# A ring of four slot-row buffers, and expert tables behind the shared activations, in a fused mixture-of-experts block

## What was changed

The buffer of slot rows has four parts instead of two, each with a semaphore of its own. SyncE loads the first four tiles' rows together; the load for tile t waits until tile t - 4 has been transposed and read. GpSimd gathers the first second weights when all four loads have landed. On VectorE the ten shared activations of the last batch stand ahead of the tables (which expert a tile has, which rows a mixed tile gathers) instead of behind them.

```diff
+NXS = 4
-    XS = sb("slot_rows", [P, 2, ROW])
+    XS = sb("slot_rows", [P, NXS, ROW])
 # sync
-        for t in range(2):
-            sp.dma_start(XS[:, t, :], tiles[:, ORDER[t], :]).then_inc(xs[t], 16)
+        for t in range(NXS):
+            sp.dma_start(XS[:, t, :], tiles[:, ORDER[t], :]).then_inc(s_xs[t], 16)
         sp.wait_ge(s_base, B)
         sp.dma_start(out_v[:, B - 1, :, :], BASE[:, :, :]).then_inc(s_out_stored, 16)
-        for t in range(2, NTILES):
-            sp.wait_ge(s_xt_done, t - 1)
-            sp.wait_ge(s_w_done, t - 1)
-            sp.dma_start(XS[:, t % 2, :], tiles[:, ORDER[t], :]).then_inc(xs[t % 2], 16)
+        for t in range(NXS, NTILES):
+            sp.wait_ge(s_xt_done, t - NXS + 1)
+            sp.wait_ge(s_w_done, t - NXS + 1)
+            sp.dma_start(XS[:, t % NXS, :], tiles[:, ORDER[t], :]).then_inc(s_xs[t % NXS], 16)
 # gpsimd
         pool.wait_ge(s_gi, 1)
         pool.wait_ge(s_down_done, B)
-        pool.wait_ge(s_xs_a, 16)
-        pool.wait_ge(s_xs_b, 16)
+        for i in range(NXS):
+            pool.wait_ge(s_xs[i], 16)
         for m in range(2):
             second_weights(m)
 # vector
         v.tensor_copy(SLI[:, :], SLF[:, :]).then_inc(s_sl_done, 1)
 
+        for c in range(NSH * IC):
+            shared_act(M, c)
+
         v.tensor_tensor(CMO[:, :, :], IOJ[:, 0:E, :], CFO[:, 1, :].unsqueeze(1).to_broadcast([P, E, E]),
                         ALU.is_ge).then_inc(s_r_ejo, 1)
...
             k += 1 + (ORDER[t] < NMIX)
-        for c in range(NSH * IC):
-            shared_act(M, c)
 # tensor
         def slot_x(t, p):
-            pe.wait_ge(xs[p], 16 * (t // 2 + 1))
+            pe.wait_ge(s_xs[t % NXS], 16 * (t // NXS + 1))
             pe.wait_ge(s_xst_done, t)
             for cc in range(CC):
-                last = nc.tensor.transpose(psX[:, cc * P:(cc + 1) * P], XS[:, p, cc * P:(cc + 1) * P], IDENT[:, :])
+                last = nc.tensor.transpose(psX[:, cc * P:(cc + 1) * P], XS[:, t % NXS, cc * P:(cc + 1) * P], IDENT[:, :])
```

More of the change, by code:

```diff
@@ L176, in build @@
     s_rows_done = sem("rows_done")
-    s_xs_a = sem("xs_a")
-    s_xs_b = sem("xs_b")
+    s_xs = [sem("slot_rows_%d" % i) for i in range(NXS)]
     s_xt_done = sem("xt_done")
@@ L383, in _ @@
         tiles = slots.rearrange("(j p) c -> p j c", p=P)
-        xs = (s_xs_a, s_xs_b)
-        for t in range(2):
-            sp.dma_start(XS[:, t, :], tiles[:, ORDER[t], :]).then_inc(xs[t], 16)
+        for t in range(NXS):
+            sp.dma_start(XS[:, t, :], tiles[:, ORDER[t], :]).then_inc(s_xs[t], 16)
         sp.wait_ge(s_base, B)
         sp.dma_start(out_v[:, B - 1, :, :], BASE[:, :, :]).then_inc(s_out_stored, 16)
-        for t in range(2, NTILES):
-            sp.wait_ge(s_xt_done, t - 1)
-            sp.wait_ge(s_w_done, t - 1)
-            sp.dma_start(XS[:, t % 2, :], tiles[:, ORDER[t], :]).then_inc(xs[t % 2], 16)
+        for t in range(NXS, NTILES):
+            sp.wait_ge(s_xt_done, t - NXS + 1)
+            sp.wait_ge(s_w_done, t - NXS + 1)
+            sp.dma_start(XS[:, t % NXS, :], tiles[:, ORDER[t], :]).then_inc(s_xs[t % NXS], 16)
     @block.gpsimd
@@ L1037, in _, with weights @@
             k += 1 + (ORDER[t] < NMIX)
-        for c in range(NSH * IC):
-            shared_act(M, c)
[L1042 to L1047, removed]
+        def weights(t):
+            i, j = t % NXS, ORDER[t]
+            dve.wait_ge(s_xs[i], 16 * (t // NXS + 1))
+            v.tensor_scalar(WM[:, t:t + 1], XS[:, i, C:C + 1], EJV[:, j:j + 1], XS[:, i, C + 2:C + 3], ALU.is_equal,
                             ALU.mult).then_inc(s_w0_done, 1)
-            v.tensor_copy(TK[:, t:t + 1], XS[:, p, C + 3:C + 4]).then_inc(s_tk_done, 1)
+            v.tensor_copy(TK[:, t:t + 1], XS[:, i, C + 3:C + 4]).then_inc(s_tk_done, 1)
             dve.wait_ge(s_w0_done, t + 1)
-            v.tensor_tensor(WT[:, t:t + 1], WM[:, t:t + 1], XS[:, p, C + 1:C + 2], ALU.add).then_inc(s_w_done, 1)
+            v.tensor_tensor(WT[:, t:t + 1], WM[:, t:t + 1], XS[:, i, C + 1:C + 2], ALU.add).then_inc(s_w_done, 1)
         def gate_up(t, p):
@@ L1077, in _ @@
         for t in range(NTILES):
-            weights(t, t % 2)
+            weights(t)
             gate_up(t, t % 2)
@@ L1199, in _ @@
         for t, ps in ((0, psI), (1, psR)):
-            pe.wait_ge((s_xs_a, s_xs_b)[t], 16)
+            pe.wait_ge(s_xs[t], 16)
             for cc in range(CC):
```

## The computation

```python
scores = sigmoid(xt @ w_router.T)                  # 1024 x 8
topk_w, topk_i = top_k(scores, 2)
topk_w = topk_w / sum(topk_w)
comb[t, topk_i[t]] += topk_w[t]
out = sum_e comb[t, e] * ((silu(xt @ wg[e].T) * (xt @ wu[e].T)) @ wd[e].T)
out = out + sum_j (silu(xt @ sg[j].T) * (xt @ su[j].T)) @ sd[j].T
return x1 + out
```

## Baseline

| | before |
|---|---|
| median of 3 runs | 363.44 us (360.45 to 366.21) |
| the profiled execution: its own time | 362.34 us |
| its span in the profile | 360.4 us |
| TensorE matmuls busy | 297.7 us (83%) |
| VectorE busy | 186.5 us (52%) |
| ScalarE busy | 122.0 us (34%) |
| GpSimd busy | 75.5 us (21%) |
| 20 loads of slot rows, median from issue to landing | 2.2 us |

### Profiler output for the unedited kernel

One profiled execution on the slowest core, in us unless ns is written; L12 is line 12 of the kernel. 1 busy time (PEld: TensorE's weight loads), 2 busy tenths in 40 slices (PEclk: granted clock), 3 DMA queues, 4 the chain that ended last, 5 costly groups with the idle time before them and its releaser, 6 DMA issues. The chain is left out here.

```text
span 360.4 us, 4231 instructions
## 1 busy us (share of the span) xinstructions
PE 297.7 (83%) x1336; PEld 218.1 (61%) x1336; DVE 186.5 (52%) x448; ACT 122.0 (34%) x224; POOL 75.5 (21%) x91
## 2 busy tenths in 40 slices
PE   0363969898989898959992999979699999999980
PEld 0242858776878687748861665445456566677660
DVE  5989889988999899695201021212111322122210
ACT  6043736664666466102020122111112112121210
POOL 5815000000000000047520022214132323311311
PEclk9995899999999999998998799989999999999997
DMA  8999910000000003994258012453633132331121
GB/s 242 440 335 412 429 73 0 0 31 0 0 0 29 1 0 113 382 385 173 96 169 350 1 31 44 98 184 60 230 44 44 31 44 35 56 44 31 15 29 15
DMA packets 14993, 42.30 MB, mean 117 GB/s; under 512 B 1664, under 2 KB 12160, under 8 KB 13184
## 3 DMA queue, kind: packets, MB, share of 16 engines
q1 hardware_dynamic: 10032, 28.80, 22.0%
q0 software_dynamic: 4800, 13.14, 14.9%
q10 hardware_dynamic: 144, 0.14, 0.3%
HBM read 32.96 MB, written 9.12 MB: 117 GB/s over the span
## 5 line engine op out<-in xcount | busy, mean ns | idle before, releaser
L1135 PE MATMUL ps<-sb_x_t,sb_weights 128*128 128x256 f32 x320 | 73.2, 386 | 10.2 <-DVE sb_shared_act L824 10.2
L1228 PE MATMUL ps<-sb_weights,sb_slot_x_t 128*128 x192 | 74.6, 539 | 0.3 <-ACT sb_slot_x_t L680 0.3
L1135 PEld LDWEIGHTS ps<-sb_x_t,sb_weights 128*128 128x128 f32 x320 | 61.2, 194 | 20.4 <-DVE sb_shared_act L824 12.2
L1058 DVE TENSOR_TENSOR sb_shared_act<-sb_shared_act,ps 128x640 f32<-128x640 f32 x20 | 16.4, 822 | 105.3 <-PE ps L1228 88.2
L479 POOL DMA_INDIRECT out<-sb_weighted,sb_slot_token_idx x24 | 37.4, 1557 | 121.3 <-DVE sb_slot_token_idx L1074 64.9
L1228 PEld LDWEIGHTS ps<-sb_weights,sb_slot_x_t 128*128 128x128 f32 x192 | 36.6, 198 | 33.9 <-issue 33.1
L465 POOL DMA_INDIRECT slots<-sb_x_rows,sb_slot_idx x16 | 15.6, 977 | 129.8 <-DVE sb_slot_idx L995 125.2
L1146 PE MATMUL ps<-sb_weights,sb_shared_act 128*128 128x256 f32 x160 | 37.0, 383 | 5.4 <-DVE sb_shared_act L824 5.4
L676 ACT COPY sb_shared_act<-ps 128x640 f32<-128x640 f32 x20 | 13.9, 693 | 74.8 <-PE ps L1254 74.8
L1228 PE MATMUL ps<-sb_weights,sb_shared_act 128*128 x160 | 37.7, 382 | 0.9 <-ACT sb_shared_act L676 0.9
L1146 PEld LDWEIGHTS ps<-sb_weights,sb_shared_act 128*128 128x128 f32 x160 | 29.8, 190 | 11.6 <-DVE sb_shared_act L824 7.8
(11 more groups left out here) (188 smaller groups left out, 370.0 us busy)
## 6 DMA issues: line engine op xcount, KB each, us to landing
sb_weights<-wall SPq DMA_DIRECT2D x10, 1920.0 KB, 14.3
slots<-sb_zero_row SPq DMA_DIRECT2D x1, 2600.0 KB, 23.9
sb_slot_rows<-slots SPq DMA_DIRECT2D x20, 130.0 KB, 2.2
out<-sb_base_rows SPq DMA_DIRECT2D x4, 256.0 KB, 6.2
sb_weights<-fT SPq DMA_DIRECT2D x1, 768.0 KB, 5.9
sb_weights<-xT SPq DMA_DIRECT2D x1, 768.0 KB, 7.3
out<-sb_weighted,sb_slot_token_idx POOLq DMA_INDIRECT x24, 3.8
sb_weights<-fT SPq DMA_DIRECT2D x1, 256.0 KB, 3.5
```

What stands on the lines that cost most here:

```text
L1058: v.tensor_tensor(GA, SG, psGU[p][:, I:2 * I], ALU.mult).then_inc(s_ga_done, 1)
L1135: last = mm(PS[:, c % 4, g * T:(g + 1) * T], WE[:, E + j, a0:a0 + P], X2T[:, hc, :], start=(hc == 0), stop=(hc == CC - 1))
L1228: return mm(out_cols, lhsT, wflat[:, bass.ds(e * WCOLS + a0, n)], start=start, stop=stop)
```

## On the chip

New time over old: 0.9604, so faster.

| | before | after |
|---|---|---|
| median, side by side (4 runs each) | 361.94 us (360.22 to 366.21) | 346.95 us (345.76 to 348.63) |
| ratio, with its 95% interval | | 0.9604 [0.9527, 0.9682] |
| the profiled execution: its own time, its span | 362.34, 360.4 us | 346.84, 344.9 us |
| TensorE waits for slot rows in the tiles | 12.1 us | none |

The kernel is 4.0% faster, 15.0 us by the medians. The ratio leaves out one run of before, 366.21 us, that was over 1.5% above the fastest; the medians take in all runs.

The account below looks back on a forecast made before the run. TensorE was taken to set the end, held up by a late VectorE activation and late slot rows. Savings of 6.2 + 5.0 + 2.8 + 4.1 = 18.1 us from 363.4 gave 345.3 us, 340 to 352 in 8 cases of 10.

Parts of the forecast that it names:

- The first row wait: TensorE's wait for the third tile's rows, 7.1 us: four buffers save 6.2 us, the rest is waiting for VectorE's product.
- The other two waits: TensorE's two further waits for slot rows in the tiles, 5.0 us together, go whole.
- Clock: Matmuls slowed behind stops: 1.4 us lost behind the 3.97 us stop, the same estimated behind two row waits, 2.8 us.
- Order of the tables: Shared activations ahead of tables remove the 3.97 us stop and its 1.4 us; rows landing at 181.17 us leave 4.1 us.
- The sum: Over the whole kernel: 6.2 + 5.0 + 2.8 + 4.1 = 18.1 us off 363.4 us, giving 345.3 us.
- The other side: Loads still fall behind gathers, mixed tiles wait for gathered weights; only 4.1 us stay, 359 us; within 2% has chance 0.06.

Follow-up runs that it names:

- first pair of traces: The first profiled execution of the old kernel and of the changed kernel, both unaltered: 362.34 us and 346.84 us.
- another pair: Second trace of the unaltered old kernel and third of the unaltered changed kernel, both from another chip: 359.40 us and 343.41 us, one run each.
- second trace of the old kernel: The old kernel profiled once more with no edit, on another chip: 359.40 us, one run.
- third trace: The changed kernel profiled a third time with no edit, on another chip: 343.41 us, one run.
- eight traces: All profiled executions: old kernel twice, changed kernel three times, four buffers alone, table order alone, old kernel without gathers; 343.41 to 362.34 us.

## Afterwards

### Why the prediction was right, and where its terms were off

The prediction was 345.3 us, 340 to 352; the measured median was 346.95 us, and 15.0 us were gained where 18.1 were forecast. The main cause of the gain is that TensorE no longer waits for slot rows: a load of rows that was issued behind a gather of weights landed up to 10.2 us after its issue, and TensorE stood still 12.1 us in three places for that. With the four buffers alone, the order of the tables left as it was, the kernel took 347.72 us against 361.26 (ratio 0.965, 0.961 to 0.969), and with the gathers left out of the old kernel, still with two buffers, the slowest load took 3.0 us and those waits were gone.

- *The first row wait, 7.1 us, leaves 0.9 and gives 6.2.* In the first traces of the two kernels it gave 6.55 us between the first expert matmul and the activations' transposes behind it. TensorE now stops there 0.77 us for VectorE's product, the next wait in line, as forecast.
- *The other two waits give 5.0 us.* They gave 5.4: 2.4 in front of the 6th tile's activations and 3.0 in front of the 8th's. Three tiles of lead cover a load that takes 8.5 us.
- *Clock, 2.8 us, estimated from another stop.* In the first pair of traces the two stretches behind the waits gave 3.5 us (1.84 and 1.69), in another pair, with a second trace of the old kernel, 0.9 (0.78 and 0.14): there the clock did not fall behind the old kernel's second row wait. The size depends on the execution, and one trace could not give it.
- *Order of the tables, 4.1 us.* TensorE's first row transposes came 4.10 us earlier, and were then held by rows in flight, as forecast. But only 3.26 reached the experts, a step that the forecast did not have. The second tile's rows land 0.6 us behind the first's, and TensorE transposes them ahead of the first expert; behind that it waits 0.75 us instead of 0.33. The profile puts this wait down to ScalarE's copies, but the copy that the first expert needs ended 0.93 us before the expert began, so why the wait grew stays open. Alone the new order gave 357.83 us against 361.26 (ratio 0.991, 0.986 to 0.996).
- *The sum.* Counted from VectorE's cast into slot indices, the last instruction ahead of the change, 18.94 us were gained in the first pair of traces, where the sum said 18.1, and 16.1 in the other pair: 6.5 from the first wait, 4.2 from the other two, 0.9 from the clock and 4.5 from the order.
- *What failed* is that this sum was taken from the whole time as if all ahead of the change stood still. In the profiled execution of the changed kernel TensorE ran at half clock from 146 to 153 us, in unchanged code: ten matmuls took 4.62 us instead of 2.40, the cast began 3.4 us later (0.5 us of that was lost ahead of this stretch), and 18.9 became 15.5. In a third trace of the same kernel, on another chip, the clock stayed up, the cast began at 157.0 us, and the time was 343.41 us. An old kernel with only the gathers left out had the low clock there too (cast at 160.4 us), so the change is not what it takes. How much of the shortfall in the medians, 3.1 us, is this stretch and how much the clock term is not shown, as few of those runs were traced.
- *Luck.* The sum was taken from 363.4 us, the median of three runs of the old kernel; with a fourth run the median was 361.9. That 1.5 us made up for half of the shortfall, so the time came within 1.7 us of the forecast.
- *The other side*, mixed tiles that wait for their gathered weights, did not come: no such wait is in the traces of the changed kernel. The gathers begin 27.0 us behind the cast, 26.9 before, though they now wait for four loads.

On the loads, the Trainium skill, page "DMA: Bandwidth & Descriptors", section "Queues, rings and completion order", says that each DMA engine goes round between the queues that have work and takes a whole packet from one before it turns to the next. The rows and the gathers are on different queues here: without the gathers the software queue moved 5.28 MB instead of 13.14, and the hardware queue 28.80 as before. The rows landed late all the same, 10.2 us against 3.0 without gathers. That fits this rule if such a packet holds an engine for long, which no run here shows.

On the clock, the Trainium skill, page "TensorE: Matmul & The Clock Gate", section "What's actually happening", says of the matmuls ahead of the clock's rise that one and the same kernel has a varying number of them at the low clock from run to run. The traces agree that it varies, and show it in the middle of a kernel: 4.62 and 2.40 us for the same ten matmuls.

### What to carry to other kernels

A small load that is asked for when its buffer comes free can be late by about as long as a bulk transfer beside it takes: here 10.2 us, where the gathers took 9.4 at the median. Ask for it ahead of the bulk transfer, or with a lead longer than the slowest landing in the trace. When two traces are compared, set both to the last instruction ahead of the change first: what differs there need not be the change's, and in one pair here it hid 3.4 of 18.9 us. Take a second trace of each kernel too: two traces of the old kernel differed by 3.0 us behind that instruction. A wait that goes leaves the next one in line; read its end from the trace, and take it off the gain.

### What the runs showed of the hardware that was not expected

The granted clock can fall behind stops as short as 1.25 and 0.57 us, which come close together: in three of eight traces TensorE ran at half clock for some 7 us behind them, in the other five not, and it cost about 3 us of the time to the cast. After a row wait of 2.2 us it fell in the first trace of the kernel before and not in the second. Why it falls in one execution and not in the next, no run here shows.

The two parts add up within the scatter of the runs, although both act on the same 30 us. With the order of the tables alone the gathers began 1.2 us earlier and the third tile's load was asked for 3.8 us earlier, and the wait behind them stayed at 6.6 us, where it was 7.0 and 7.1 in the two traces of the old kernel.
